# Local attention softmax: row sums from ScalarE's accumulator, exponential cut in four

## The chip, the cores and the metric

The kernel runs on the 8 cores of one Trainium2 chip. Every core works on one batch element and all run the same program. The metric is the device time of the slowest core in microseconds (us). Engines are named as the profile does: PE (TensorE matmul) and PEld (its weight loads), DVE (VectorE), ACT (ScalarE), POOL (GpSimd), SP (SyncE). Each works through its own queue in order and waits on semaphores for the others.

## The reference

Four pairs of layers on x (8, 256, 128), of which the last one's second half matters here: six local layers, each an attention with 16 heads of 64 over windows of 32 tokens that look one window back, and a gated FFN. The attention's softmax, cut to what matters:

```python
sim = jnp.einsum('bhwie,bhwje->bhwij', bq, bk2) * QK_SCALE     # QK_SCALE = 8.0
sim = jnp.where(mask, -jnp.finfo(sim.dtype).max, sim)
attn = jax.nn.softmax(sim, -1)
out = jnp.einsum('bhwij,bhwje->bhwie', attn, bv2)
...
for i in range(DEPTH):                                         # DEPTH = 6
    x = attn_layer(shift_tokens(x), Wqkv[i], q_scale[i], k_scale[i], Wo[i]) + x
    x = ffn_layer(shift_tokens(x), ln_g[i], ln_b[i], W1[i], b1[i], W2[i], b2[i]) + x
```

## The kernel before

The first part of the kernel (to about 619 us) computes the layers ahead of the local ones. The local layers follow as a pipeline of 24 steps k: 6 layers x 2 blocks of 128 tokens x 2 groups of heads ("quads"). Each engine has a function for one turn k, written for even k (`first_turn_...`) and odd k (`second_turn_...`), and the order of the calls in it is the order of the engine's queue. Turn k works at the front of step k (queries, keys, values, norms, first scores) and at the back of step k - 1 (softmax, attention, output). In odd turns from k = 3 the FFN of the block that has just ended goes in between. So the pattern repeats with every pair of turns, that is with every block of 128 tokens, twelve times.

The softmax of a step is done in two halves b, each of 128 partitions by NG = 4 groups of GK = 96 keys, so 384 columns in one tile. For one half, with the lines of the profile:

- PE: scores (L1620 the band, L1624 the products), signal `lo_s`
- DVE, `centre_dve`: maxima of the four groups (L2033), subtraction (L2035), signal `lo_sub`
- ACT, `exp_act`: one exponential of 384 columns (L1832), signal `lo_p`
- DVE, `sum_dve`: sums of the four groups (L2039), reciprocals (L2041); `normalise_dve`: the product with them (L2045), signal `lo_pn`
- PE transposes (L1632), ACT copies to SBUF (L1836), PE attends (L1646), ACT keeps each head's own rows (L1825, two instructions), PE forms the output (L1680)

Around it stand: PE's queries and keys (L1604), values (L1639, copied by ACT L1876) and norms (L1670); DVE's shuffles (L2055) and rotations (L2060, L2066, L2105, L2112 and its half of L2022); ACT's squares (L1849, L1851), logarithms (L1855, L1859) and roots (L1866, L1872); POOL's products (L1995, L1997, L2000) and its half of the rotated queries (L2022). The FFN of a block: DVE adds the output (L2077) and copies a shifted half (L2080), PE centres it (L1768) and takes its variance (L1774), ACT squares and roots it (L1928, L1933, L1935), DVE scales it (L2090, L2093), PE multiplies (L1791), ACT applies the Gelu (L1949, between two table loads L1946 and L1954), DVE gates (L2118), PE multiplies (L1803), DVE adds (L2127), and ACT (L1840) and DVE (L1845) copy the block into the next layer's input.

The instruction order around the softmax on ACT and DVE:

```python
# ACT, even turn: squares, exp(m, 1), values(k, 0), log of the query norm, probs(m, 0), root, ...
# ACT, odd turn:  exp(m, 0), log, FFN, root, FFN, exp(m, 1), values(k, 0), ... , exp(n, 0), outputs(m, 1)
# DVE, both:      sum(m, 0), centre(m, 1), ..., normalise(m, 0), ..., sum(m, 1), normalise(m, 1), rotations
```

Here m = k and n = k + 1 are counts for the signals. In an even turn the exp(m, 0) was issued at the end of the odd turn ahead as exp(n, 0).

Of the kernel before, what the change touches and what calls it, by code (L numbers as in the profile page):

```python
# [9 lines left out]
ALU = mybir.AluOpType  # L10
ACT = mybir.ActivationFunctionType
AX = mybir.AxisListType
# [6 lines left out]
NC = T // CH  # L19
BPC = CH // S  # L20
NT = CH // P
# [19 lines left out]
NG = 2 * BG  # L41
# [114 lines left out]
def build(nc, x_d, ctx_d, ctxtok_d, fside_d, w_d, c_d, la_d, lf_d, out_d):  # L156
    ctx = ExitStack()
    with ctx:
        def sb(name, shape, dt=F32):
# [5 lines left out]
            "lo_nk": ("f1_ln", 1), "lo_nq": ("f1_r", 1), "lo_o1": ("f1_q", NC), "lo_o2": ("f1_qT", NC),  # L165
            "lo_p": ("f1_qT_saved", NC), "lo_pn": ("f1_ln2", 1), "lo_pt": ("f1_r2", 1), "lo_q": ("f1_q2T", NC),
            "lo_qu": ("f1_q2T_saved", NC), "lo_rec": ("f1_q2", NC), "lo_rk": ("f1_down", NC), "lo_rq": ("f1_y", NC),
            "lo_s": ("f1_yT", NC), "lo_sum": ("f1_up", NC * NT), "lo_v1": ("f1_ms2", NC * NT),
            "g3_scores": ("ff0_up", NC * FJ), "g3_centred": ("ff0_h", NC * FJ), "g3_exp": ("ff0_down", NC), "g3_p": ("ff0_y", NC),
            "g3_pT": ("at_qt", 2 * NC), "g3_pT_saved": ("at_q", 2 * NC), "g3_o": ("at_y", 2 * B), "g3_o_saved": ("at_o_saved", 2 * B),  # L170
            "g3_y": ("at_exp", 4 * B), 
# [11 lines left out]
        def sem(name):  # L183
            name = reused.get(name, (name, 0))[0]
            if name not in sems:
                sems[name] = ctx.enter_context(nc.semaphore(name))
            return sems[name]

        def need(name, count):

            return sem(name), reused.get(name, (name, 0))[1] + count
# [1364 lines left out]
        def take(n):  # L1556
            place[0] += n
            return big[:, place[0] - n:place[0]]
# [7 lines left out]
        o_sb, p_t, prob_l = take(CH), take(2 * CH), take(2 * NG * GK)  # L1566
# [17 lines left out]
        centred_l = small[:, 64:64 + 2 * NG * GK]  # L1584
        bandb = [identb_more[:, i * NG * GK:(i + 1) * NG * GK] for i in range(2)]
        pmx, psum_, prec = ([small[:, (2 * i + h) * NG:(2 * i + h + 1) * NG] for h in range(2)] for i in range(3))
# [240 lines left out]
        def half_of(v, b):  # L1827
            return v[:, b * NG * GK:(b + 1) * NG * GK]

        def exp_act(act, m, b):  # L1830
            act.wait_ge(*need("lo_sub", 2 * m - 1 + b))
            nc.scalar.activation(half_of(prob_l, b), half_of(centred_l, b), ACT.Exp, scale=8.0).then_inc(sem("lo_p"), 1)  # L1832

        def probs_act(act, m, b):
            act.wait_ge(*need("lo_pt", 2 * m - 1 + b))
# [55 lines left out]
        def first_turn_act(act, k):  # L1891
            n, m = k + 1, k
            front, back = k < STEPS, 0 < k <= STEPS
            if front:
                squares_act(act, k)
            if back:
                exp_act(act, m, 1)
            if front:
                values_act(act, k, 0)
                logq_act(act, n)  # L1900
            if back:
                probs_act(act, m, 0)
            if front:
                rootq_act(act, n)
                logk_act(act, n)
                rootk_act(act, n)
                values_act(act, k, 1)
            if back:
                probs_act(act, m, 1)
                outputs_act(act, m, 0)  # L1910
            if front:
                squares_act(act, k + 1)
            if back:
                outputs_act(act, m, 1)

        def second_turn_act(act, k):
# [3 lines left out]
            if back:  # L1920
                exp_act(act, m, 0)
# [14 lines left out]
            if back:  # L1936
                exp_act(act, m, 1)
# [86 lines left out]
        def by_group(v, b):  # L2024
            return half_of(v, b).rearrange("p (g k) -> p g k", k=GK)
# [10 lines left out]

        def sum_dve(dve, m, b):
            dve.wait_ge(*need("lo_p", 2 * m - 1 + b))
            nc.vector.tensor_reduce(psum_[b], by_group(prob_l, b), AX.X, ALU.add).then_inc(sem("lo_sum"), 1)  # L2039
            dve.wait_ge(*need("lo_sum", 2 * m - 1 + b))  # L2040
            nc.vector.reciprocal(prec[b], psum_[b]).then_inc(sem("lo_rec"), 1)  # L2041

        def normalise_dve(dve, m, b):
# [24 lines left out]
        def local_turn_dve(dve, k):  # L2068
# [12 lines left out]
            if back:  # L2081
                sum_dve(dve, m, 0)
                centre_dve(dve, m, 1)
# [14 lines left out]
            if back:  # L2098
                sum_dve(dve, m, 1)
                normalise_dve(dve, m, 1)  # L2100
# [343 lines left out]
```

## Time and profile before

| | |
|---|---|
| runs, us | 967.99 median of 3 (965.22, 967.99, 1038.29) |
| profiled execution, us | 969.01 |
| its span on the slowest core, us | 967.2 (cores 958.8 to 967.2) |
| mean granted clock of the cores | 0.838 to 0.843 of full speed |
| busy share over the span | PE 69%, DVE 68%, ACT 53%, POOL 30% |
| local layers | from about 619 us to the end |

The profiled execution is one of the program's executions, on the slowest core. What lies between its time and its span is 1.8 us. Rows give the start of an instruction in us from the span's start, its duration, and in brackets the time its engine sat idle ahead of it with what ended that. Neighbours on an engine can overlap: an instruction starts before the one ahead has ended.

### The profile page before, as it was taken

What the parts mean: (1) busy time and instruction counts of PE and PEld (TensorE: products, weight loads), DVE (VectorE), ACT (ScalarE), POOL (GpSimd) and SP (SyncE); (2) the same over time, 40 slices, a digit from 0 to 9 for tenths busy, and PEclk for the clock granted to TensorE, in tenths of its full rate; (3) what the DMA queues carried; (4) which work ended last, traced back from release to release, by engine and by line L of the source; (5) the groups of instructions that cost most, each with busy time, mean ns of one, the idle gap of its engine ahead of it and who ended that gap; (6) DMA issues with size and microseconds to landing.
All of it is one profiled execution on the core that took longest, in us unless ns stands there. A gap on an engine that the chain in (4) does not pass through costs nothing.

```text
span 967.2 us, 11550 instructions; the slowest of 8 cores (958.8 to 967.2 us)
## 1 busy us (share of the span) xinstructions
PE 669.3 (69%) x4025; PEld 430.4 (44%) x4026; DVE 660.2 (68%) x1445; ACT 510.3 (53%) x879; POOL 294.5 (30%) x240
## 2 busy tenths in 40 slices
PE   5798989598400003425888644799999999989995
PEld 2454335343200002205455212466776777767774
DVE  2684237743588997788557385478778888788782
ACT  3375547114100000683588442367778777877783
POOL 0462003613000000000466031444445455544450
PEclk9699999799655556755889875699999999999996
DMA  6374000000000000000000300200302011030000
GB/s 175 124 244 127 0 0 1 0 1 0 10 21 14 8 19 1 0 0 1 1 1 1 110 1 0 110 1 2 110 1 89 23 57 56 1 111 1 2 1 6
DMA packets 7977, 34.58 MB, mean 36 GB/s; under 512 B 2928, under 2 KB 4208, under 8 KB 5744
## 3 DMA queue, kind: packets, MB, share of 16 engines
q1 hardware_dynamic: 6944, 32.70, 10.1%
q10 hardware_dynamic: 976, 1.15, 0.5%
q8 instruction: 32, 0.52, 0.2%
q14 instruction: 25, 0.20, 0.1%
HBM read 32.01 MB, written 0.13 MB: 33 GB/s over the span
## 4 chain that ended last, share of the span: by engine, by line
PE 48%; DVE 27%; ACT 12%; issue 8%; POOL 4%; DMA 1%; POOLq 0%; DVEq 0%; ACTq 0%
PE ps L1604 5%; PE ps L1670 3%; PE ps L354 3%; PE ps L1624 3%; PE ps L1646 3%; DVE squares L1004 3%; PE ps L245 3%; DVE big L976 3%; POOL big L2022 3%; PE ps L361 2%; PE ps L1680 2%; PE ps L1639 2%; PE ps L248 2%; DVE squares L972 2%; ACT scratch L415 2%
## 5 line engine op out<-in xcount | busy, mean ns | idle before, releaser
L2022 POOL TENSOR_TENSOR big<-scratch 64x512 f32<-64x512 f32 x24 | 55.7, 2321 | 80.0 <-DVE scratch L2105 79.4
L466 POOL TENSOR_TENSOR scratch<-scratch,small 128x1024 f32<-128x1024 f32 x32 | 60.9, 1903 | 45.6 <-DVE small L521 45.6
L2264 POOL TENSOR_SCALAR x<-x,small 128x512 f32<-128x512 f32 x4 | 6.2, 1565 | 221.1 <-DVE small L2311 221.1
L255 ACT ACTIVATE scratch<-ps 128x512 f32<-128x512 f32 (+1 forms) x34 | 19.8, 583 | 100.6 <-PE ps L245 100.6
L266 DVE TENSOR_TENSOR xn<-ps,scratch 128x512 f32<-128x512 f32 (+1 forms) x33 | 22.1, 681 | 53.9 <-ACT scratch L261 53.8
L1670 PE MATMUL ps<-scratch,constants 128*128 128x512 f32 x96 | 50.9, 612 | 5.6 <-ACT log_variance L1855 5.6
L1639 PE MATMUL ps<-big 128*96 128x512 f32 x96 | 50.8, 612 | 3.6 <-ACT big L1876 3.6
L1646 PE MATMUL ps<-big 96*128 96x128 f32 x384 | 51.3, 276 | 1.4 <-ACT big L1836 1.4
L1347 PE MATMUL ps<-identity_bf,centred 88*128 88x88 bf16 x8 | 0.9, 274 | 73.9 <-DVE centred L1404 73.9
L1646 PEld LDWEIGHTS ps<-big 96*128 96x128 f32 x384 | 47.7, 192 | 8.2 <-issue 5.6
L1995 POOL TENSOR_TENSOR scratch<-big 128x512 f32<-128x512 f32 x24 | 30.6, 1275 | 68.1 <-issue 44.9
L1604 PE MATMUL ps<-big 128*128 128x128 f32 x384 | 49.3, 284 | 2.2 <-ACT big L1840 2.2
L1624 PEld LDWEIGHTS ps<-big 128*128 128x128 f32 x384 | 50.0, 194 | 0.4
L1624 PE MATMUL ps<-big 128*128 128x96 f32 x384 | 50.1, 274 | 0.0
L521 DVE TENSOR_REDUCE small<-scratch 128x16 f32<-128x1024 f32 x32 | 39.0, 1218 | 16.2 <-ACT scratch L444 13.4
L1604 PEld LDWEIGHTS ps<-big 128*128 128x128 f32 x384 | 46.9, 199 | 3.4 <-issue 3.4
L2033 DVE TENSOR_REDUCE small<-ps 128x4 f32<-128x384 f32 x48 | 26.1, 544 | 31.9 <-PE ps L1624 31.6
L354 PE MATMUL ps<-constants,scratch 128*128 128x128 f32 x256 | 39.3, 302 | 11.1 <-ACT scratch L415 9.7
L410 ACT ACTIVATE big<-ps 128x1024 f32<-128x1024 f32 x32 | 32.8, 1025 | 22.5 <-PE ps L354 22.4
L245 PE MATMUL ps<-x,constants 128*128 128x512 f32 (+1 forms) x52 | 31.6, 713 | 16.9 <-DMA constants<-constants_d 10.8
L354 PEld LDWEIGHTS ps<-constants,scratch 128*128 128x128 f32 x256 | 31.0, 154 | 25.5 <-ACT scratch L415 22.0
L2045 DVE TENSOR_TENSOR big<-big,small 128x384 f32<-128x384 f32 x48 | 39.3, 818 | 0.8
(351 smaller groups left out, 1903.8 us busy)
## 6 DMA issues: line engine op xcount, KB each, us to landing
big<-local_attn SPq DMA_DIRECT2D x6, 2050.0 KB, 8.3
big<-fside SPq DMA_DIRECT2D x8, 1024.0 KB, 7.1
big<-local_ffn SPq DMA_DIRECT2D x6, 537.5 KB, 3.9
weights<-weights_d SPq DMA_DIRECT2D x1, 2164.0 KB, 13.7
constants<-constants_d SPq DMA_DIRECT2D x1, 1296.5 KB, 12.0
x<-x_t SPq DMA_DIRECT2D x1, 1024.0 KB, 7.9
weights<-weights_d SPq DMA_DIRECT2D x1, 968.0 KB, 9.5
weights<-weights_d SPq DMA_DIRECT2D x1, 516.5 KB, 8.7
```

Of the source, the lines that this page charges most:

```text
L245: nc.tensor.matmul(bank(c)[:, 0:w], C("centre"), part(src, c, w), start=True, stop=True).then_inc(sem("ln_centred"), 1)
L354: ins = nc.tensor.transpose(bank(TURN_BANK + a // 4)[:, a % 4 * P:(a % 4 + 1) * P], prob[j % 3][:, a * P:(a + 1) * P], ident)
L410: nc.scalar.activation(probT[b % 2][:, :, t, :], bank(TURN_BANK, 2).rearrange("p (a q) -> p a q", a=H // 2), ACT.Copy)\
L466: nc.gpsimd.tensor_tensor(by_head(prob[j % 3]), by_head(prob[j % 3]), per_head(mx[j % 2]), ALU.subtract)\
L521: nc.vector.tensor_reduce(mx[j % 2].rearrange("p (r h) -> p r h", r=4), by_head(prob[j % 3]), AX.X, ALU.max)\
L1604: ins = nc.tensor.matmul(out[:, h * BT:(h + 1) * BT], LA(l, name)[:, at:at + P], xs[l % 2][:, WIN + blk * BT:WIN + (blk + 1) * BT], start= ...
L1624: ins = nc.tensor.matmul(bank(5)[:, g * GK:(g + 1) * GK], q_bd[k % 2][:, at:at + P], k_rot[:, quad * PH + b * 2 + g // BG, first:first + G ...
L1639: return nc.tensor.matmul(bank(3)[0:GK, :], xs[l % 2][:, first:first + GK], LA(l, "wv")[:, quad * CH:(quad + 1) * CH], start=True, stop=True)
L1646: ins = nc.tensor.matmul(bank(O_BANKS[b])[:, g * P:(g + 1) * P], v_win[k % 2][0:GK, v_at:v_at + P], p_t[0:GK, at:at + P], start=True, stop ...
L1670: nc.tensor.matmul(bank(2), C("headsum"), squares, start=True, stop=True).then_inc(sem(signal), 1)
L2022: return eng.tensor_tensor(dst, by_window(tq), by_window(rq), ALU.mult)
L2045: nc.vector.tensor_tensor(by_group(prob_l, b), by_group(prob_l, b), per_key(prec[b]), ALU.mult)\
```

## The change

The exponential of a half is issued as four activations, one per group of 96 columns, each with an accumulator output that writes the sum of its row into one column of `psum_`. The signal `lo_p` comes with the last one. DVE's sum of the groups and its signal `lo_sum` are gone; the reciprocal waits for `lo_p`.

```diff
--- before.py
+++ after.py
@@ -165,7 +165,7 @@
             "lo_nk": ("f1_ln", 1), "lo_nq": ("f1_r", 1), "lo_o1": ("f1_q", NC), "lo_o2": ("f1_qT", NC),
             "lo_p": ("f1_qT_saved", NC), "lo_pn": ("f1_ln2", 1), "lo_pt": ("f1_r2", 1), "lo_q": ("f1_q2T", NC),
             "lo_qu": ("f1_q2T_saved", NC), "lo_rec": ("f1_q2", NC), "lo_rk": ("f1_down", NC), "lo_rq": ("f1_y", NC),
-            "lo_s": ("f1_yT", NC), "lo_sum": ("f1_up", NC * NT), "lo_v1": ("f1_ms2", NC * NT),
+            "lo_s": ("f1_yT", NC), "lo_v1": ("f1_ms2", NC * NT),
             "g3_scores": ("ff0_up", NC * FJ), "g3_centred": ("ff0_h", NC * FJ), "g3_exp": ("ff0_down", NC), "g3_p": ("ff0_y", NC),
             "g3_pT": ("at_qt", 2 * NC), "g3_pT_saved": ("at_q", 2 * NC), "g3_o": ("at_y", 2 * B), "g3_o_saved": ("at_o_saved", 2 * B),
             "g3_y": ("at_exp", 4 * B), 
@@ -1829,7 +1829,10 @@
 
         def exp_act(act, m, b):
             act.wait_ge(*need("lo_sub", 2 * m - 1 + b))
-            nc.scalar.activation(half_of(prob_l, b), half_of(centred_l, b), ACT.Exp, scale=8.0).then_inc(sem("lo_p"), 1)
+            for g in range(NG):
+                ins = nc.scalar.activation(by_group(prob_l, b)[:, g, :], by_group(centred_l, b)[:, g, :], ACT.Exp, scale=8.0,
+                                           accum_out=psum_[b][:, g:g + 1])
+            ins.then_inc(sem("lo_p"), 1)
 
         def probs_act(act, m, b):
             act.wait_ge(*need("lo_pt", 2 * m - 1 + b))
@@ -2036,8 +2039,6 @@
 
         def sum_dve(dve, m, b):
             dve.wait_ge(*need("lo_p", 2 * m - 1 + b))
-            nc.vector.tensor_reduce(psum_[b], by_group(prob_l, b), AX.X, ALU.add).then_inc(sem("lo_sum"), 1)
-            dve.wait_ge(*need("lo_sum", 2 * m - 1 + b))
             nc.vector.reciprocal(prec[b], psum_[b]).then_inc(sem("lo_rec"), 1)
 
         def normalise_dve(dve, m, b):
```

The instructions of the changed kernel stand 3 lines further down after `exp_act` and 1 further down after `sum_dve`. On ACT, at the end of an odd turn's FFN and into the even turn (L1840 is the copy of the block into the next layer's input), there stood:

```order
L1840 COPY big<-z 64x128
L1832 ACTIVATE big<-small 128x384
L1825 ACTIVATE big<-ps 64x256 x2
L1849 ACTIVATE scratch<-big 128x512
L1851 ACTIVATE scratch<-big 128x512
L1832 ACTIVATE big<-small 128x384
L1876 ACTIVATE big<-ps 96x512
L1855 ACTIVATE log_variance<-ps,constants 128x512
```

and now stands:

```order
L1843 COPY big<-z 64x128
L1833 ACTIVATE big,small<-small 128x96 x4
L1825 ACTIVATE big<-ps 64x256 x2
L1852 ACTIVATE scratch<-big 128x512
L1854 ACTIVATE scratch<-big 128x512
L1833 ACTIVATE big,small<-small 128x96 x4
L1879 ACTIVATE big<-ps 96x512
L1858 ACTIVATE log_variance<-ps,constants 128x512
```

Each exponential has become four; nothing else has moved. On DVE at the same place, from the FFN's last addition (L2127, now L2128) on, there stood:

```order
L2127 SCALAR_TENSOR_TENSOR z<-ps,big,z 128x128
L1845 COPY big<-z 64x128
L2039 TENSOR_REDUCE small<-big 128x4
L2041 RECIPROCAL small<-small 128x4
L2033 TENSOR_REDUCE small<-ps 128x4
L2035 TENSOR_TENSOR small<-ps,small 128x384
L2055 STREAM_SHUFFLE big<-ps 128x512 x2
L2045 TENSOR_TENSOR big<-big,small 128x384
L2060 TENSOR_TENSOR scratch<-ps,big 128x512
L2066 TENSOR_TENSOR scratch<-ps,big 128x512
L2039 TENSOR_REDUCE small<-big 128x4
```

and now stands:

```order
L2128 SCALAR_TENSOR_TENSOR z<-ps,big,z 128x128
L1848 COPY big<-z 64x128
L2042 RECIPROCAL small<-small 128x4
L2036 TENSOR_REDUCE small<-ps 128x4
L2038 TENSOR_TENSOR small<-ps,small 128x384
L2056 STREAM_SHUFFLE big<-ps 128x512 x2
L2046 TENSOR_TENSOR big<-big,small 128x384
L2061 TENSOR_TENSOR scratch<-ps,big 128x512
L2067 TENSOR_TENSOR scratch<-ps,big 128x512
```

The two reductions ahead of the reciprocals are gone. On DVE in the odd turn, from the FFN's copy L2080 (now L2081) on, there stood:

```order
L2080 COPY y<-z 64x127
L2039 TENSOR_REDUCE small<-big 128x4
L2041 RECIPROCAL small<-small 128x4
L2033 TENSOR_REDUCE small<-ps 128x4
L2035 TENSOR_TENSOR small<-ps,small 128x384
L2045 TENSOR_TENSOR big<-big,small 128x384
L2090 TENSOR_TENSOR xn<-ps,xn 128x128
L2093 TENSOR_SCALAR xn<-xn,big 128x128
L2066 TENSOR_TENSOR scratch<-ps,big 128x512
L2039 TENSOR_REDUCE small<-big 128x4
L2041 RECIPROCAL small<-small 128x4
```

and now stands:

```order
L2081 COPY y<-z 64x127
L2042 RECIPROCAL small<-small 128x4
L2036 TENSOR_REDUCE small<-ps 128x4
L2038 TENSOR_TENSOR small<-ps,small 128x384
L2046 TENSOR_TENSOR big<-big,small 128x384
L2091 TENSOR_TENSOR xn<-ps,xn 128x128
L2094 TENSOR_SCALAR xn<-xn,big 128x128
L2067 TENSOR_TENSOR scratch<-ps,big 128x512
L2042 RECIPROCAL small<-small 128x4
```

Here too the two sums are gone and the order of the rest is as it was.

## Rows read from the trace of the kernel before

**Rows 1.** The page, part 1: busy us, share of the span, instructions.

```profile
PE 669.3 (69%) x4025; PEld 430.4 (44%) x4026; DVE 660.2 (68%) x1445; ACT 510.3 (53%) x879; POOL 294.5 (30%) x240
```

**Rows 2.** Windows: one block; the tail. Busy us and (x count), PEclk, DMA.

```profile
core 0: us, PE busy (x) PEld busy (x) DVE busy (x) ACT busy (x) POOL busy (x), PEclk, DMA share, GB/s
751.40:778.90 27.50, 25.12 (x172) 19.97 (x171) 22.49 (x48) 21.49 (x42) 14.08 (x12) 1.00 0.05 18
951.00:957.00 6.00, 3.50 (x12) 2.61 (x12) 0.70 (x3) 1.86 (x6) 0.00 (x0) 0.55 0.00 0
```

**Rows 3.** The chain that ended last: start us, us, what.

```profile
655.24 1.16 DVE y L2080
...
768.10 4.11 issue
...
930.99 1.15 DVE y L2080
```

**Rows 4.** Groups by form on ACT: busy us, mean ns of one, idle before.

```profile
L1832 ACT ACTIVATE big<-small 128x384 f32<-128x384 f32 x48 | 24.8, 517 | 14.9 <-DVE small L2035 14.9
...
L1935 ACT ACTIVATE xn<-xn 128x128 f32<-128x128 f32 x12 | 3.7, 312 | 0.4
...
L1184 ACT ACTIVATION_READ_ACCUMULATOR scratch<-big 128x1 f32 x15 | 2.9, 190 | 0.0
...
L1167 ACT ACTIVATE small<-small 128x16 f32<-128x16 f32 x1 | 0.2, 218 | 0.0
```

**Rows 5.** ACT in order of time in the earlier layer: start us, us.

```profile
416.49 0.62 ACT L1184 ACTIVATE scratch<-big 128x512 f32<-128x512 f32 x1
417.01 0.19 ACT L1184 ACTIVATION_READ_ACCUMULATOR scratch<-big 128x1 f32 x1
417.10 0.62 ACT L1179 ACTIVATE big<-big 128x512 f32<-128x512 f32 x1
...
425.52 0.19 ACT L1184 ACTIVATION_READ_ACCUMULATOR scratch<-big 128x1 f32 x1
425.71 0.63 ACT L1179 ACTIVATE big<-big 128x512 f32<-128x512 f32 x1
```

**Rows 6.** ACT in order of time, one block: start us, us, [idle before].

```profile
768.83 0.51 ACT L1832 ACTIVATE big<-small 128x384 f32<-128x384 f32 x1
769.24 0.58 ACT L1876 ACTIVATE big<-ps 96x512 f32<-96x512 f32 x1
...
777.38 0.30 ACT L1840 COPY big<-z 64x128 f32<-64x128 f32 x1 [0.55 <-DVE z L2127]
777.59 0.52 ACT L1832 ACTIVATE big<-small 128x384 f32<-128x384 f32 x1
...
780.63 0.63 ACT L1849 ACTIVATE scratch<-big 128x512 f32<-128x512 f32 x1 [1.71 <-DVE big L2055]
...
781.81 0.51 ACT L1832 ACTIVATE big<-small 128x384 f32<-128x384 f32 x1
782.34 0.59 ACT L1876 ACTIVATE big<-ps 96x512 f32<-96x512 f32 x1
782.98 0.69 ACT L1855 ACTIVATE log_variance<-ps,constants 128x512 f32<-128x512 f32 x1
```

**Rows 7.** DVE in order of time, the same block.

```profile
766.58 0.55 DVE L2039 TENSOR_REDUCE small<-big 128x4 f32<-128x384 f32 x1
...
770.22 0.54 DVE L2039 TENSOR_REDUCE small<-big 128x4 f32<-128x384 f32 x1
...
778.14 0.55 DVE L2039 TENSOR_REDUCE small<-big 128x4 f32<-128x384 f32 x1 [0.53 <-ACT big L1832]
778.73 0.18 DVE L2041 RECIPROCAL small<-small 128x4 f32<-128x4 f32 x1
...
779.87 0.73 DVE L2055 STREAM_SHUFFLE big<-ps 128x512 f32<-128x512 f32 x1
```

**Rows 8.** PE in order of time, the same block.

```profile
774.72 0.32 PE L1620 MATMUL ps<-quantised,identity_bf 128*128 128x384 bf16 x1 [1.09 <-POOL big L2022]
...
783.82 1.10 PE L1670 MATMUL ps<-scratch,constants 128*128 128x512 f32 x2 [0.43 <-ACT log_variance L1855]
```

## The prediction

> **What bounds the kernel now.** I read the views in this order: engine totals, one block's window, the chain that ended last, then ACT, DVE, PE and POOL in order of time. The totals [rows 1] only say that no engine is full over the whole span. The changed code runs in the local layers alone: 24 steps, two to a block of 128 tokens, so twelve blocks. The FFN of a block begins with the copy L2080. The chain has one such copy per block, from 655.24 to 930.99 us for ten blocks between the two that stand in [rows 3]: 27.58 us a block. In such a block [rows 2] PE is busy 25.12 us, DVE 22.49, ACT 21.49, POOL 14.08, at a granted clock of 1.00, so it is full of in-order queues that hand over to each other with little slack. Two places in a block matter.
>
> First, in an odd turn the chain stands at "issue" for 4.11 us from 768.10 [rows 3]. In that time DVE goes through its queue without a gap, two of the removed sums among it (766.58 and 770.22) [rows 7]; then come POOL's half of the rotated queries and the scores, for which PE had waited 1.09 us at 774.72 [rows 8]. This stretch hangs on DVE.
>
> Second, in the even turn PE goes on without a gap to the key norm L1670 at 783.82, where it waits 0.43 us for ACT's logarithm L1855 [rows 6, 8]. So both ACT and PE have next to no slack there, and PE's queue behind that matmul (values, attention, the next queries and keys, the output) waits too.
>
> **What the change costs and saves.** DVE loses 48 sums of 0.54 to 0.55 us. Start of the sum to start of the reciprocal is 778.14 to 778.73, so 0.59 us of its queue each [rows 7].
>
> ACT gets, for each of the 48 halves, four exponentials of 96 columns and four accumulator reads for one exponential of 384 columns. The exponential of 384 takes 517 ns; SBUF activations of 128 and of 16 columns take 312 and 218 ns [rows 4]. Between the last two, 96 columns come to about 285 ns (218 + 80/112 x 94). Every accumulating activation in the trace is followed by an instruction of its own that reads the accumulator, 190 ns [rows 4]. How they queue is seen in the earlier layer that uses it: activation at 416.49, its read at 417.01, the next activation at 417.10 [rows 5]. The activation takes 0.62 and frees the queue 0.10 us before it ends, the read does so too: it costs 0.09 us of queue. So a piece takes 0.285 - 0.10 = 0.19, its read 0.09 to 0.10, and a half 4 x 0.285 = 1.14 us of ACT's queue, where the one exponential holds it 0.41 (768.83 to 769.24) [rows 6]. That is **0.73 us more ACT queue a half**, nearly 3 us a block. The last read ends 3 x 0.285 + 0.19 + 0.19 = 1.24 us after the first piece starts. Before, the reciprocal started 1.14 us after the exponential (777.59 to 778.73) [rows 6, 7]; now 1.24 + 0.03 = 1.27. **The chain exponential to reciprocal gets 0.13 us longer, not shorter**, although a DVE instruction is gone.
>
> By the Trainium skill ("ScalarE: Activation LUTs", What ACT_TABLE_LOAD costs) an ACTIVATE with immediate scale and bias takes 186 ns and 0.833 ns a column and overlaps the next by about 93 ns, which speaks against cutting one in four. The 517 ns of the row agree with its 506; its 266 ns for 96 columns would make the half 0.08 us cheaper, and the sum below some 2 us smaller.
>
> The bounds of a piece with its read: 0.285 if both overlap; if neither does, 0.285 + 0.19 = 0.475, a half 1.90 us. Between them lie the reads after which the next activation came 0.19 later (425.52 to 425.71) [rows 5], where it also waited for DVE: 0.385 and 1.54. I take 0.285: the pieces have no wait between them, as in the tight rows. Below 0.285 nothing in the rows goes.
>
> **Walking a block**, each start against its old one:
> - Odd turn. The first half's pieces run beside the copy L2080 on DVE (1.15 us in the chain) and hide behind it. The second half (768.83) is queued behind the FFN's two small activations, so it can't come earlier; its last read ends at 768.83 + 1.24 = 770.07. DVE waits at L2090 for those same small activations, so of the two sums removed here only the second shortens DVE's way: qa, POOL and the first scores come 0.55 us earlier. ACT is 0.73 us later from there, through the tables and the Gelu.
> - At 777.38 ACT has waited 0.55 us for DVE's L2127 [rows 6], so it was free at 776.83; now at 777.56, and the copy L1840 starts about 0.17 late. The first half's exponential starts 0.17 late (777.76), the reciprocal 0.17 + 0.13 = 0.30 late (779.03), and so do the maxima, the subtraction and the two shuffles (779.87) behind it on DVE. So the 0.55 us gained are used up here: PE arrives earlier, but ACT does not.
> - ACT's square at 780.63 waited 1.71 us for that shuffle [rows 6], so it is 0.30 late, and the second half's exponential starts at 782.11. 1.14 us later comes the values copy, and 0.49 after it the logarithm L1855: 783.74 instead of 782.98, **0.76 us late**.
> - PE's L1670 follows at 784.58 instead of 783.82, and all of PE's queue behind it. What DVE saves by the fourth sum lies beside this. The odd turn's FFN copy follows PE's output product, so the next block starts 0.76 us late.
>
> The sum: ten blocks x 0.76 = 7.6 us. The first blocks, before 655 us, have one such even turn with less around it: 0.5. In the tail the two last halves lie on the path: the first I estimate at the 0.58 us of ACT's lateness that a block's waits let through at most, the second at the 0.13 of the longer chain: 0.7. Together 8.8 us. The profiled execution took 969.0 us, so 977.8; the median of the runs shown lies 1.0 below that execution, so **977 us**, +0.9%.
>
> **Rivals.**
> - *Reads overlap less* (0.385 a piece). For: half the reads of rows 5. Against: those were paced by DVE. ACT's queue +1.13 a half, exponential to reciprocal 1.54 + 0.03 - 1.14 = 0.43 longer. So the second half starts 1.13 - 0.55 + 0.43 = 1.01 late, at 782.82, and the logarithm at 782.82 + 1.54 + 0.49 = 784.85, 1.87 late. Twelve blocks: 22 us, 990.
> - *ACT becomes the bound outright*, slower than before: pieces and reads don't overlap (0.475). Queue +1.49, reciprocal 0.79 later, so 1.73 late at the second half and, by the same walk, 2.95 at the logarithm; 0.6 more where the first half outlasts the copy L2080 in the odd turn. 12 x 2.95 to 3.55 = 35 to 43 us: 1003 to 1011. For it: the fixed part of an activation, 0.2 us, is most of a piece. Against: rows 5. In this walk 0.1 us on a piece is 1.1 us on a block, so from about 0.36 us a piece on the loss passes 2%.
> - *DVE's queue is what bounds it*, faster: the 0.55 us of the odd turn reach the next block because ACT's lateness is absorbed in its waits (1.71 us at 780.63 and the 0.55). For: ACT is 78% busy in a block, and PE waits for DVE and POOL at 774.72. Against: the reciprocal behind the late exponential takes the shuffles with it. 12 x 0.55 = 6.6: 961. If all four sums counted, 12 x 4 x 0.59 = 28 us, 940, which needs DVE never to wait.
> - *The clock falls.* In the tail PE is granted 0.55 from 951 us, after stretches with waits [rows 2]; in a block it is 1.00. PE's busy share would go from 25.12/27.5 to 25.12/28.3, so I give it little; a few blocks at half clock would cost tens of us.
>
> **How the numbers follow.** Forecast 0.60 (971 to 984, for 0.3 to 1.2 us a block), reads overlapping less 0.15, ACT the bound 0.06, DVE's bound 0.16, the clock 0.03. The range of 961 to 991 holds the forecast, the mid price and the small gain, and leaves out some 0.12. A measurement of this kernel tells some 2% from no change; that is 949 to 987. Slower by over 2%: the last two of the slower cases and half of the mid price, 0.16. Faster by over 2%: 0.02. Within: 0.82.
>
> **What would show it.** Right: pieces of about 0.28 us with a read each, starts 0.28 apart; 1.1 us between a half's first piece and the next activation; reciprocals that wait for ACT in the even turn; no reciprocal in the odd turn that waits; PE's wait for the logarithm in the even turn grows from 0.43 to about 1.7 us and the one for POOL at the first scores remains; a period of 28.3 us. Wrong: a period under 27.6, or pieces starting 0.38 us or more apart, or a granted clock under 1.00 before 940 us.

## The result and the profile after

The changed kernel takes 971.23 us in the median against 967.99; the ratio is 1.0049, with a 95% interval of 1.0028 to 1.0070. So it is slower by half a per cent. All ratios, and the medians of the table, leave out the executions in which one die ran at a lower granted clock; where most were like that, of the kernel or of the one before beside it (the ones marked in the table), the ratio proves little and the block is read on cores that ran at the usual clock. Of what is left, the medians are 971.11 and 966.87 us.

The page after, part 1, beside [rows 1]:

```profile
PE 671.9 (69%) x4026; PEld 431.6 (45%) x4026; DVE 656.1 (68%) x1397; ACT 539.8 (56%) x1215; POOL 288.1 (30%) x240
```

A block is best timed from the start of ACT's square in one FFN (L1928, now L1931) to that of the next. In the profiled executions ten blocks take 275.75 us before and 282.46 after: 27.58 and 28.25 us a block. One of the ten before takes 27.89 us and each of the other nine 27.53 to 27.55, so against such a block the change adds 0.71 us. (e1, e3, e5 and e12 have one long block in ten too.) The window of one block, beside [rows 2]:

```profile
core 5: us, PE busy (x) PEld busy (x) DVE busy (x) ACT busy (x) POOL busy (x), PEclk, DMA share, GB/s
764.97:793.22 28.25, 25.41 (x171) 20.09 (x170) 22.69 (x44) 24.00 (x71) 13.09 (x12) 1.00 0.01 2
```

Against [rows 2] ACT is busy 24.00 us instead of 21.49, DVE 22.69 instead of 22.49 although four sums are gone, POOL 13.09 instead of 14.08, all at a granted clock of 1.00.

The groups on ACT (busy us, mean ns of one, idle before), beside [rows 4]:

```profile
L1833 ACT ACTIVATE big<-small 128x96 f32<-128x96 f32 x192 | 51.6, 269 | 12.4 <-DVE small L2038 12.3
...
L1833 ACT ACTIVATION_READ_ACCUMULATOR big<-small 128x1 f32 x192 | 36.0, 187 | 0.0
```

ACT in order of time through one block, beside [rows 6]: start us, duration us.

```profile
766.67 0.27 ACT L1833 ACTIVATE big<-small 128x96 f32<-128x96 f32 x1
766.84 0.19 ACT L1833 ACTIVATION_READ_ACCUMULATOR big<-small 128x1 f32 x1
766.93 0.27 ACT L1833 ACTIVATE big<-small 128x96 f32<-128x96 f32 x1
...
767.74 0.57 ACT L1879 ACTIVATE big<-ps 96x512 f32<-96x512 f32 x1
...
775.35 0.30 ACT L1843 COPY big<-z 64x128 f32<-64x128 f32 x1
775.55 0.28 ACT L1833 ACTIVATE big<-small 128x96 f32<-128x96 f32 x1
...
778.66 0.63 ACT L1852 ACTIVATE scratch<-big 128x512 f32<-128x512 f32 x1 [1.13 <-DVE big L2056]
...
779.84 0.27 ACT L1833 ACTIVATE big<-small 128x96 f32<-128x96 f32 x1
...
781.03 0.59 ACT L1879 ACTIVATE big<-ps 96x512 f32<-96x512 f32 x1
781.52 0.68 ACT L1858 ACTIVATE log_variance<-ps,constants 128x512 f32<-128x512 f32 x1
```

Each read starts 0.17 us after its activation, the next activation 0.09 after that, and a half holds the queue 1.07 us (766.67 to 767.74), where it held it 0.41. The copy L1843 no longer waits for DVE (it waited 0.55). From the half at 775.55 to the shuffles and squares and from the half at 779.84 to the logarithm at 781.52 runs the chain that sets the block: counted from the FFN's square, the copy starts 0.13 us later than before, the shuffle and ACT's square 0.19, and the logarithm 0.70. DVE in the same block, beside [rows 7]:

```profile
770.08 1.74 DVE L2113 TENSOR_TENSOR big<-scratch 128x512 f32<-128x512 f32 x1
...
776.76 0.18 DVE L2042 RECIPROCAL small<-small 128x4 f32<-128x4 f32 x1 [1.79 <-ACT big L1833]
...
777.90 0.73 DVE L2056 STREAM_SHUFFLE big<-ps 128x512 f32<-128x512 f32 x1
```

The reciprocal at 776.76 comes 1.21 us after its exponential began, against 1.14 before: nothing gained by the lost sum. It waited 1.79 us for ACT. PE, beside [rows 8]:

```profile
768.36 1.10 PE L1639 MATMUL ps<-big 128*96 128x512 f32 x2 [1.05 <-ACT big L1879]
...
772.07 0.32 PE L1620 MATMUL ps<-quantised,identity_bf 128*128 128x384 bf16 x1
...
782.34 1.10 PE L1670 MATMUL ps<-scratch,constants 128*128 128x512 f32 x2 [1.19 <-ACT log_variance L1858]
```

PE's wait for the logarithm grew from 0.43 to 1.19 us. The wait of 1.09 us for POOL at the first scores is gone; in its place PE waits 1.05 us earlier on, at 768.36, for the values copy L1879 that stands behind the pieces on ACT. The first scores still start 0.49 us earlier than before (7.10 us after the FFN's square instead of 7.59). POOL's half of the rotated queries took 1.77 us, where it took 2.37 in each of the ten blocks before:

```profile
769.50 1.77 POOL L2025 TENSOR_TENSOR big<-scratch 64x512 f32<-64x512 f32 x1 [5.22 <-DVE scratch L2106]
```

and DVE's key rotation L2113, which followed it at 0.68 us before, now took 1.74.

Where the time went, by the medians of the eight cores in the profiled executions: from the first local layer's input (DVE L266) to the first FFN's copy 39.8 us instead of 40.8, -1.0; ten blocks +6.5; after the eleventh FFN's copy 36.5 instead of 35.2, +1.3. That is +6.8 in the local layers. The part of the program ahead of them, which the change leaves alone, ended 1.0 earlier (at 608.9 instead of 609.9), and the median span rose from 961.6 to 967.6.

The metric, the slowest core, rose less: 967.2 to 969.4 us, as the cores lay 8.4 us apart before and 2.9 after. The larger part of the distance stands ahead of the changed code: before, the slowest core entered the local layers at 613.3, 3.4 later than the median. It also took 1.2 us more than each other core up to the first FFN and 1.0 more at the end; after, all cores entered within 2.3 us of each other.

### The profile page after: what moved, and what is told of

It reads as the page before. It is cut to its first block, busy times and chain, and to the rows that moved or that the text cites. A ratio compares the mean times of both kernels' runs of the same rounds, so it can differ in the third digit from the quotient of the medians.

```text
span 969.4 us, 11839 instructions; the slowest of 8 cores (966.5 to 969.4 us)
## 1 busy us (share of the span) xinstructions
PE 671.9 (69%) x4026; PEld 431.6 (45%) x4026; DVE 656.1 (68%) x1397; ACT 539.8 (56%) x1215; POOL 288.1 (30%) x240
## 4 chain that ended last, share of the span: by engine, by line
PE 38%; ACT 28%; DVE 25%; issue 5%; POOL 3%; DMA 1%; DVEq 0%; ACTq 0%
ACT big L1833 5%; PE ps L354 3%; DVE squares L1004 3%; PE ps L245 3%; DVE big L976 3%; PE ps L1604 3%; PE ps L361 2%; PE ps L1646 2%; PE ps L248 2%; PE ps L1639 2%; DVE squares L972 2%; ACT log_variance L1858 2%; ACT scratch L415 2%; ACT big L1879 2%; ACT L1957 1%
## 5 line engine op out<-in xcount | busy, mean ns | idle before, releaser
L2025 POOL TENSOR_TENSOR big<-scratch 64x512 f32<-64x512 f32 x24 | 42.3, 1761 | 72.6 <-DVE scratch L2106 72.5
L266 DVE TENSOR_TENSOR xn<-ps,scratch 128x512 f32<-128x512 f32 (+1 forms) x33 | 22.1, 681 | 54.9 <-ACT scratch L261 54.8
L1833 ACT ACTIVATE big<-small 128x96 f32<-128x96 f32 x192 | 51.6, 269 | 12.4 <-DVE small L2038 12.3
L2046 DVE TENSOR_TENSOR big<-big,small 128x384 f32<-128x384 f32 x48 | 45.8, 954 | 0.8
```

The lines of the kernel that those rows point to most:

```text
L1833: ins = nc.scalar.activation(by_group(prob_l, b)[:, g, :], by_group(centred_l, b)[:, g, :], ACT.Exp, scale=8.0, accum_out=psum_[b][:, g:g ...
L2025: return eng.tensor_tensor(dst, by_window(tq), by_window(rq), ALU.mult)
L2046: nc.vector.tensor_tensor(by_group(prob_l, b), by_group(prob_l, b), per_key(prec[b]), ALU.mult)\
```

## The experiments

A, B, C and D are a block's four halves in order: A and B the odd turn's first and second, C the one at its end, D the even turn's second, ahead of the logarithm. "Block" is a tenth of ten blocks in the profiled execution. Each ratio is to executions of the kernel before that ran beside it.

| kernel | block us | median us | ratio to before, 95% |
|---|---|---|---|
| before | 27.58 | 966.87 | 1 |
| the change | 28.25 | 971.11 | 1.0049 (1.0028 to 1.0070) |
| e1 pieces, sums on DVE | 27.96 | 969.48 | 1.0029 (1.0013 to 1.0045) |
| e2 one exponential, one read | 26.95 | 955.9 | 0.9887 (0.9849 to 0.9924) |
| e3 reads and sums | 28.83 | 979.8 | 1.0133 (1.0095 to 1.0172) |
| e4 change, log first | 27.23 | 962.03 | 0.9949 (0.9932 to 0.9965) |
| e5 before, log first (marked) | 27.57 | | 1.0061 (0.9986 to 1.0136) |
| e6 as e4, B on DVE (marked) | 27.55 | | 0.9888 (0.9745 to 1.0031) |
| e7 as e4, C alone accumulated (marked) | 27.53 | | none |
| e8 change, D on DVE (marked) | 27.57 | 964.37 | 0.9863 (0.9761 to 0.9965) |
| e9 before, a write between | 27.55 | 964.78 | 0.9988 (0.9973 to 1.0002) |
| e10 as e4, A on DVE | 27.21 | 962.30 | 0.9954 (0.9940 to 0.9968) |
| e11 as e4, A and D on DVE | 27.22 | 962.67 | 0.9964 (0.9947 to 0.9980) |
| e12 before, a wait between | 27.70 | 967.82 | 1.0003 (0.9993 to 1.0014) |

**e1, cutting without reading.**

```diff
-            nc.scalar.activation(half_of(prob_l, b), half_of(centred_l, b), ACT.Exp, scale=8.0).then_inc(sem("lo_p"), 1)
+            for g in range(NG):
+                ins = nc.scalar.activation(by_group(prob_l, b)[:, g, :], by_group(centred_l, b)[:, g, :], ACT.Exp, scale=8.0)
+            ins.then_inc(sem("lo_p"), 1)
```

> Four exponentials of 96 columns a half, without accumulators; the sums stay on DVE. My theory (the loss comes from ACT's queue in two of a block's halves and passes to PE through the logarithm of the even turn): a piece alone holds ACT 0.17 us, so a half 0.70 instead of 0.41, and the reciprocal comes 0.28 later. The odd turn's 0.29 us vanish in ACT's old wait of 0.55; then 0.28 + 0.29 less about 0.13 of slack: a block 0.4 to 0.5 us longer than before (28.0), 972 to 973 us. Rival (the accumulator reads are the cost, cutting is free): 27.6 us a block, 968. Rival (the gain of DVE's lost sums hides a far larger cost of cutting): over 28.3 us a block, above 975.

The group of the pieces on ACT:

```profile
L1833 ACT ACTIVATE big<-small 128x96 f32<-128x96 f32 x192 | 38.0, 268 | 14.1 <-DVE small L2037 14.1
```

A block took 27.96 us, 0.38 more than before: the cost of cutting alone, just under what my walk gave. The whole, 969.5 us, is less than the 972 to 973 expected. So neither the reads alone nor the cutting alone is the cost, and neither rival holds.

**e2, the sums gone and almost nothing on ACT.**

```diff
             for g in range(NG):
-                ins = nc.scalar.activation(by_group(prob_l, b)[:, g, :], by_group(centred_l, b)[:, g, :], ACT.Exp, scale=8.0,
-                                           accum_out=psum_[b][:, g:g + 1])
...
+            nc.scalar.activation(half_of(prob_l, b), half_of(centred_l, b), ACT.Exp, scale=8.0,
+                                 accum_out=psum_[b][:, 0:1]).then_inc(sem("lo_p"), 1)
...
-            nc.vector.reciprocal(prec[b], psum_[b]).then_inc(sem("lo_rec"), 1)
+            nc.vector.reciprocal(prec[b], psum_[b][:, 0:1].broadcast_to([P, NG])).then_inc(sem("lo_rec"), 1)
```

> One exponential of 384 columns with one accumulator read, no sum on DVE. Left out: the sums by group; the row is divided by the sum over its four groups. It shows what the lost DVE sums are worth when ACT pays almost nothing (0.1 us of queue a half) and the reciprocal comes 0.5 us sooner. My theory: faster than before, 26.8 to 27.1 us a block, 959 to 963 us. Rival (the four sums lie beside other work, so taking them off DVE is worth nothing): 27.5 us a block, 967. Rival (DVE's queue is the whole bound): 4 x 0.59 us a block, 25.2, about 940.

The kernel leaves out the sums by group: each group is divided by the sum over all four. 26.95 us a block. Taking the sums off DVE is worth 0.63 us a block when ACT pays one read a half; the change pays 1.30 us more than this kernel.

**e3, reads and sums.** The exponentials of the change write their sums to a spare place, and DVE keeps its own:

```diff
+        pacc = [small[:, 32 + h * NG:32 + (h + 1) * NG] for h in range(2)]
...
+                                           accum_out=pacc[b][:, g:g + 1])
...
             nc.vector.tensor_reduce(psum_[b], by_group(prob_l, b), AX.X, ALU.add).then_inc(sem("lo_sum"), 1)
```

> Four pieces with accumulators as in the change, but written to a spare place, and the DVE sums kept. My theory: of the four sums only the one at the end of the odd turn, which the even turn's shuffles wait behind, is on the path: a block 0.6 us longer than the changed kernel (28.8), 977 to 979 us. Rival (DVE's load counts in all four): 2.3 us a block longer, about 997. Rival (the sums hide): 28.25 as the changed kernel, 971.

28.83 us, 0.58 more than the change: of four lost sums of 0.59 one counts in the change. ACT shows which one, here after an FFN's square at 770.11:

```profile
785.54 0.27 ACT L1834 ACTIVATE big<-small 128x96 f32<-128x96 f32 x1
...
787.22 0.67 ACT L1859 ACTIVATE log_variance<-ps,constants 128x512 f32<-128x512 f32 x1
```

Half D starts 15.43 us after the square and the logarithm 17.11, both 0.56 later than in the change, and PE's wait for the logarithm stays at 1.19: it is C's sum, ahead of the shuffles. With the sums of A and B back the first scores are 0.48 us later (7.58), and that hides.

**e4, the logarithm ahead of the pieces.** In the changed kernel, ACT's even turn:

```diff
-            if back:
-                exp_act(act, m, 1)
             if front:
                 values_act(act, k, 0)
                 logq_act(act, n)
             if back:
+                exp_act(act, m, 1)
                 probs_act(act, m, 0)
```

> The changed kernel, with ACT's values copy and logarithm of the query norms in the even turn moved ahead of the second half's exponential. My theory: the logarithm starts 1.0 us earlier, as soon as PE's norm product ends, and PE's wait of 1.2 us for it goes to about 0.1; the exponential comes 1.1 us later, where DVE and POOL have that much to spare. A block 0.8 to 1.0 us shorter than the changed kernel, 27.3 to 27.45, total 960 to 963 us, so faster than before too. Rival (ACT's load and its port or queue as a whole set the block, the order is of no matter): 28.2 us a block, 971. Rival (the exponential's delay passes to the scores through DVE and POOL): 28.5 or more, above 974.

ACT and then PE in order of time, at the even turn:

```profile
786.02 0.63 ACT L1854 ACTIVATE scratch<-big 128x512 f32<-128x512 f32 x1
786.68 0.59 ACT L1879 ACTIVATE big<-ps 96x512 f32<-96x512 f32 x1
787.22 0.69 ACT L1858 ACTIVATE log_variance<-ps,constants 128x512 f32<-128x512 f32 x1
787.81 0.27 ACT L1833 ACTIVATE big<-small 128x96 f32<-128x96 f32 x1
```

```profile
788.05 1.10 PE L1670 MATMUL ps<-scratch,constants 128*128 128x512 f32 x2 [0.19 <-ACT log_variance L1858]
```

Only then do the pieces begin (787.81). The logarithm now follows the squares and the values copy, PE waits 0.19 us for it instead of 1.19, and a block is 1.02 us shorter than in the change. The whole is 0.5% faster than the kernel before. This move alone turns the loss into a gain: what the change saved on DVE was there, behind ACT.

**e5, the same move in the kernel before.** The diff is the one of e4.

> The kernel before (one exponential, sums on DVE) with the same move: values copy and logarithm of the query norms ahead of the second half's exponential in the even turn. My theory: nothing to gain, since there the logarithm already starts when PE's norm product ends (782.98 after 782.96): 27.5 to 27.6 us a block, 966 to 967 us; so the move pays only where ACT is late. Rival (the move pays by itself and the changed softmax is a loss beside it): 26.6 to 27.0 us a block, below 961.

27.57 us a block, as before: nothing, as the logarithm there never waited for the exponential (it starts at 782.98 [rows 6], as PE's norm product ends).

**e8, half D alone undone in the change.** `exp_act` and `sum_dve` take the way of before for the halves that are not listed:

```diff
+        ACCUMULATED = [(0, 0), (1, 0), (1, 1)]
...
+            if (m % 2, b) not in ACCUMULATED:
+                nc.scalar.activation(half_of(prob_l, b), half_of(centred_l, b), ACT.Exp, scale=8.0).then_inc(sem("lo_p"), 1)
+                return
```

> The changed kernel in its own order, with the second half in the even turn alone put back to one exponential and a DVE sum. My theory: the logarithm behind it starts 0.6 us sooner, and the DVE sum hides: 27.6 us a block, 966 to 967 us, the time of before. Rival (the loss stands at the odd turn, where ACT is late through tables and Gelu): 28.2 us a block, 971.

27.57 us, the block of before. PE's wait at the key norm:

```profile
779.12 1.10 PE L1670 MATMUL ps<-scratch,constants 128*128 128x512 f32 x2 [0.54 <-ACT log_variance L1867]
```

With D put back, the wait falls from 1.19 to 0.54. Undoing this one half, with its four reads and three extra activations, takes away the whole loss of the change.

**e6, e7, e10, e11: which halves gain in the log-first order.** `ACCUMULATED` lists A, C, D in e6, C in e7, B, C, D in e10, and B, C in e11.

> The log-first kernel with one of a block's four halves put back to one exponential and a sum on DVE: the second half in the odd turn, which ACT's tables, Gelu and the next layer's copy queue behind. My theory: ACT gets 0.66 us back there, DVE's sum of 0.59 hides in the way to POOL and the first scores, which has 0.8 us to spare, and the copy L1843 then waits for DVE again: 26.6 to 26.8 us a block, 955 to 957 us. Rival (DVE's lost sum there was needed): 27.2 or more, 962.

> The log-first kernel with accumulators in one half alone, the one at the end of the odd turn; the other three have one exponential and a sum on DVE. My theory: against the run before this one ACT also gets 0.66 us back ahead of the FFN's first copy, where PE waits 0.33 us for it; the even turn's second half comes out even. 26.3 to 26.7 us a block, 952 to 956 us. Rival (what is gained is DVE's time in all halves): 27.3 us a block or more, 964.

Both were misses: 27.55 and 27.53 us, the block of before. In e6 POOL's half in the odd turn (766.48) and in the even turn (780.44), then PE at the first scores:

```profile
766.48 2.37 POOL L2033 TENSOR_TENSOR big<-scratch 64x512 f32<-64x512 f32 x1 [5.80 <-DVE scratch L2117]
...
780.44 1.77 POOL L2033 TENSOR_TENSOR big<-scratch 64x512 f32<-64x512 f32 x1 [1.26 <-DVE scratch L2117]
```

```profile
768.95 0.32 PE L1620 MATMUL ps<-quantised,identity_bf 128*128 128x384 bf16 x1 [1.08 <-POOL big L2033]
```

I had given the way through DVE and POOL to the scores 0.8 us of room. With B's sum back on DVE, POOL's operation starts 0.59 us later (5.11 us after the FFN's square instead of 4.52) and takes 2.37 us again instead of 1.77, so PE waits 1.08 us for it. The rival was right: in this order B's sum is the one whose loss pays. That it is the sum, and not POOL's shorter operation, is seen in e2, POOL and PE after an FFN's square at 760.76:

```profile
765.28 2.38 POOL L2023 TENSOR_TENSOR big<-scratch 64x512 f32<-64x512 f32 x1 [5.19 <-DVE scratch L2104]
```

```profile
767.76 0.32 PE L1620 MATMUL ps<-quantised,identity_bf 128*128 128x384 bf16 x1 [0.41 <-issue]
```

There POOL took its long time and the first scores still came at 7.00 us after the square, 0.59 earlier than before.

> The log-first kernel with the odd turn's first half alone put back to one exponential and a DVE sum; the odd turn's second half keeps its accumulators, since putting that one back cost 0.33 us a block. Theory: ACT gets 0.66 us back ahead of the FFN's first copy, for which PE waits 0.33 us in the log-first kernel, and the DVE sum of 0.59 fits in DVE's 0.71 us of waiting ahead of L2090: 26.9 to 27.1 us a block, 957 to 960 us. Rival (DVE's shifted copy L2080 ends just then and keeps the place): 27.2, 962.

> As the run before this one, with the even turn's second half put back too, so accumulators in the odd turn's second half and in the half at its end. Theory: behind the logarithm the pieces cost ACT time that has room, and the DVE sum lies beside POOL and PE: the same 26.9 to 27.1 us a block. Rival (it lets DVE's two rotations run back to back in the even turn, POOL takes 2.37 us and the scores come late): 27.3 or more.

27.21 and 27.22, where 26.9 to 27.1 was expected, so the gain expected from ACT's freed time did not come. Against e4's 27.23, B and C are enough; A and D neither pay nor cost there. C alone gains nothing (e7), and whether B alone would do was not run. In e10 PE's wait ahead of the FFN did not go; it went over to DVE's shifted copy, as the rival had it:

```profile
786.65 0.49 PE L1768 MATMUL ps<-y,constants 128*128 128x128 f32 x2 [0.32 <-DVE y L2092]
```

**e9 and e12: why POOL's operation has two lengths.** Both are the kernel before. e9 puts `nc.vector.memset(small[:, 48:52], 0.0)` between DVE's rotated queries L2022 and its key rotation L2112 in odd turns, e12 a wait:

```diff
+                if k % 2 == 1:
+                    dve.wait_ge(*need("lo_qbd", n))
                 dve.wait_ge(*need("lo_ka", n))
                 dve.wait_ge(*need("lo_rk", n))
```

> The kernel before, with one write of four columns of constants (no SBUF input, about 60 ns) put on DVE between its half of the rotated queries L2022 and the key rotation L2112, in odd turns only. It tests what made POOL's half of the rotated queries take 1.77 us in the changed kernel and 2.37 before. Theory: both of these DVE operations read two SBUF tiles, POOL is shut out while they run back to back, and any gap between them lets POOL in, with DVE's L2112 then waiting until POOL ends. Then in odd turns POOL takes 1.77 and L2112 1.7 us, the scores start 0.6 us sooner, and a block takes 27.1 to 27.4 us, total 962 to 965. Rival (the addresses or the tables loaded on ACT decide, not the gap): 2.37 and 0.68 us as before, 27.6 a block, 967. Rival (the gap works but L2112's 1.0 us delays the gating L2118 as much): 1.77 us on POOL and 27.6 us a block.

DVE, then POOL, in e9:

```profile
769.38 0.68 DVE L2022 TENSOR_TENSOR big<-scratch 64x512 f32<-64x512 f32 x1
770.00 0.67 DVE L2114 TENSOR_TENSOR big<-scratch 128x512 f32<-128x512 f32 x1
770.01 0.06 DVE L2110 MEMSET small<- 128x4 f32 x1
```

```profile
769.42 2.38 POOL L2022 TENSOR_TENSOR big<-scratch 64x512 f32<-64x512 f32 x1 [5.78 <-DVE scratch L2105]
```

The write left no gap: the rotation behind it (L2114 there) is shown from 770.00, as soon as without it, and both lengths stay. This run tells nothing on gaps.

> The kernel before, in which DVE's key rotation L2112 in odd turns first waits for the signal of DVE's own half of the rotated queries L2022, the operation ahead of it. The write of constants of the run before left no gap (it was reported inside L2112's time) and changed nothing; this wait must leave one. Theory: the gap lets POOL's half in, so POOL 1.77 us and L2112 1.7 in odd turns instead of 2.37 and 0.68, the scores 0.6 us sooner; L2118 then waits for L2112, about 0.8 us later than before. A block 27.1 to 27.5 us, 961 to 967. Rival (a gap is not what decides; ACT's signal of the roots or the order of arrival is): 2.37 us and 0.68, 27.55 to 27.65 us a block, 967.

DVE, POOL and PE in e12:

```profile
771.60 0.68 DVE L2022 TENSOR_TENSOR big<-scratch 64x512 f32<-64x512 f32 x1
772.32 1.65 DVE L2114 TENSOR_TENSOR big<-scratch 128x512 f32<-128x512 f32 x1
```

```profile
771.64 1.77 POOL L2022 TENSOR_TENSOR big<-scratch 64x512 f32<-64x512 f32 x1 [5.78 <-DVE scratch L2105]
```

```profile
774.22 0.32 PE L1620 MATMUL ps<-quantised,identity_bf 128*128 128x384 bf16 x1 [1.20 <-DVE big L2114]
```

The wait starts the rotation 0.72 us after L2022 instead of 0.61, and that is enough: POOL takes 1.77 us and DVE's rotation 1.65. But the 27.1 to 27.5 us expected did not come: the median block is 27.65, 0.11 longer than before, since the scores need the key rotation too. PE waits 1.20 us, now for DVE.

## Why the prediction was right

The forecast was 977 us, 0.9% slower, in 961 to 991; it came out at 971.2, 0.5% slower. The direction and the path were right, the size was not: of 8.8 us forecast for the local layers 6.8 came, and of those the slowest core shows only part. The range was wide enough to hold a small gain as well, so that the time lies in it says little. Its steps:

- *The price of a piece and its read* (0.285 us): 0.268 by the trace, a half 1.07 us instead of 1.14, the queue +0.66 instead of +0.73. The reads overlap; both rivals on them fell. The activation took 269 ns, not the 285 I had drawn between two rows. The Trainium skill ("ScalarE: Activation LUTs", What ACT_TABLE_LOAD costs) gives 186 ns and 0.833 ns a column for an ACTIVATE with immediate scale and bias, which makes an estimate of 266 ns; the trace agrees with that to 3 ns.
- *Exponential to reciprocal gets no shorter*: 1.21 against the 1.27 forecast and 1.14 before. Right.
- *The chain through L1840, half C, the shuffles, half D and the logarithm*: shown by e4 (D's place), e8 (D's price) and e3 (C's sum). The walk gave 0.76 us a block; from the FFN's square to the key norm it is 17.37 us after (764.97 to 782.34) and was 16.69, 0.68 more, and the rest of the block adds 0.03.
- *DVE's sums lie beside other work but for one*: e3 gave 0.58 us for putting all four back. Right for the change. But once ACT is out of the way (e4), B's is on the path (e6). Of the two sums that I put into the 4.11 us at "issue" from 768.10, the one at 766.58 lies ahead of that stretch; the walk did not use it.
- *PE's waits*: a miss. The first scores came 0.49 us earlier, close to the 0.55 forecast, but the wait for POOL there, which I had said would remain, went: PE now waits earlier on, for ACT's values copy behind half B (1.05 us instead of 0.33). At the logarithm PE waits 1.19 us instead of the 1.7 forecast, since it gets there only 0.08 us earlier than before. It lost part of its lead at DVE's gating, which waits for ACT's Gelu, 0.65 us late behind the pieces (the second scores are 0.32 earlier), and part at the transposes ahead of the key norm (0.12 earlier). It changed nothing in the sum, as ACT sets the block from there.
- *The ends*: the stretch ahead of the first FFN was put at +0.5 us and was -1.0, the tail at +0.7 and was +1.3. With ten blocks at 6.5 us instead of 7.6 that is the whole way from 8.8 us to 6.8. Where the -1.0 comes from is open. The rest of the distance to the measured metric lies in the spread of the cores, the larger part of which stands already where they enter the local layers. Why they enter as they do, no run here tells.
- *DVE's queue as the bound*, the faster rival: false for the change. Its price, 0.55 us a block, is near what e2 (0.63) and e4 (0.35) show for kernels in which ACT is less late.

## What to carry to other kernels

Moving a reduction onto an activation's accumulator costs one read per output column and one activation per group. Here that was 0.66 us of queue for 0.59 us saved, and it did not even bring the result sooner. Ask first which instruction stands behind the longer one on its engine and who waits for that: here a 0.7 us logarithm behind one half in four made the loss, and putting it ahead made the same change a gain. Keep the accumulator for those pieces whose reduction is on the path, and look for them again once the order has changed: with the logarithm behind the pieces it was C's, with the logarithm ahead of them B's.

## What was not expected of the hardware

An operation of POOL and one of DVE that each read two SBUF tiles lengthen each other where they overlap, and which one pays hangs on less than a tenth of a microsecond. POOL's half of the rotated queries starts 0.05 us after DVE's, and DVE's next such operation, the key rotation, waits for a root on ACT. Here is that root, then DVE and POOL, in an even turn before, where the root ends 0.44 us after DVE's half starts:

```profile
785.67 0.72 ACT L1872 ACTIVATE scratch<-rstd,constants 128x512 f32<-128x512 f32 x1
785.95 0.68 DVE L2022 TENSOR_TENSOR big<-scratch 64x512 f32<-64x512 f32 x1
786.00 2.38 POOL L2022 TENSOR_TENSOR big<-scratch 64x512 f32<-64x512 f32 x1 [1.10 <-DVE scratch L2105]
786.56 0.68 DVE L2112 TENSOR_TENSOR big<-scratch 128x512 f32<-128x512 f32 x1
```

And in an odd turn after, where it ends 0.52 us after:

```profile
769.26 0.71 ACT L1875 ACTIVATE scratch<-rstd,constants 128x512 f32<-128x512 f32 x1
769.45 0.68 DVE L2025 TENSOR_TENSOR big<-scratch 64x512 f32<-64x512 f32 x1
```

The key rotation follows at 0.61 and 0.63 us, nearly the same, yet it takes 0.68 us in the one and 1.74 in the other, and POOL 2.38 and 1.77. On the slowest core of every run here the split lies there: where the root ends 0.45 us or less after DVE's half starts, or ahead of it, POOL takes 2.37 us and the rotation 0.68; where it ends at 0.49 us or later, and where a wait was put in by hand (e12), POOL takes 1.77 us, and the rotation up to 1.76 the sooner it follows. Neither way is free: the 0.6 us saved by POOL cost DVE 1.0. The Trainium skill ("SBUF — State Buffer", Who interferes with whom) says that a DVE instruction with two SBUF inputs contends with a GpSimd instruction that reads SBUF, that the shared ports are an exclusive lock, and that the order of issue decides who blocks. These lengths agree with that. That the late signal lets POOL in ahead of the rotation is the likely reading; no run shows the lock itself.
